# Expert tiles of 128 rows from tables made of the counts, with weights loaded for each tile

**Profile.** One profiled execution on the slowest core, in us unless ns is written; L12 is line 12 of the kernel. 1 busy time (PEld: TensorE's weight loads), 2 busy tenths in 40 slices (PEclk: granted clock), 3 DMA queues, 4 the chain that ended last, 5 costly groups with the idle time before them and its releaser, 6 DMA issues.

```text
span 443.9 us, 4509 instructions
## 1 busy us (share of the span) xinstructions
PE 324.8 (73%) x1242; PEld 186.2 (42%) x1242; DVE 322.8 (73%) x641; ACT 209.6 (47%) x323; POOL 324.5 (73%) x220
## 2 busy tenths in 40 slices
PE   0199752587879878798786987596449999999800
PEld 0155421233324333233322433253349988889800
DVE  6568748999999999999999999965682411112325
ACT  1014377335556664565755643126226555555601
POOL 5759702999999998899979999445767754555612
PEclk9999886599989998899989998898658999999965
DMA  4512919992899138991399846000122232544253
GB/s 93 108 24 85 419 43 236 379 387 73 266 380 314 57 67 256 324 368 39 94 324 366 270 125 222 31 1 31 54 73 69 72 102 66 173 133 142 68 169 115
DMA packets 44175, 73.48 MB, mean 166 GB/s; under 512 B 9481, under 2 KB 13899, under 8 KB 43510
## 3 DMA queue, kind: packets, MB, share of 16 engines
q1 hardware_dynamic: 40534, 67.57, 46.2%
q0 software_dynamic: 3040, 4.57, 3.5%
q10 hardware_dynamic: 576, 1.05, 0.6%
HBM read 62.20 MB, written 12.67 MB: 169 GB/s over the span
## 4 chain that ended last, share of the span: by engine, by line
PE 37%; DVE 27%; issue 13%; POOL 9%; ACT 8%; DMA 4%; SPq 1%; ACTq 0%; DVEq 0%; POOLq 0%; PEldq 0%
PE ps L1176 35%; DVE h_ring L1094 10%; POOL g_ring L542 6%; DVE ps L1081 4%; ACT a_ring L718 3%; DMA a_ring<-y_tok 2%; DVE tok L875 1%; POOL a_ring L534 1%; DVE h_ring L1163 1%; PE ps L1396 1%; DVE du L1067 1%; DVE ps L1065 1%; ACT dt L666 1%; POOL big L502 1%; DVE rstd L888 1%
## 5 line engine op out<-in xcount | busy, mean ns | idle before, releaser
L542 POOL TENSOR_TENSOR g_ring<-h_ring,big 128x1024 f32<-128x1024 f32 x64 | 149.2, 2356 | 12.6 <-DVE h_ring L1094 9.2
L1176 PE MATMUL ps<-g_ring,ident 128*128 128x512 f32 x256 | 129.2, 639 | 0.0
L1094 DVE TENSOR_TENSOR_SCAN h_ring<-a_ring,ps 128x1024 f32<-128x1024 f32 x40 | 90.8, 2280 | 0.8
L1176 PEld LDWEIGHTS ps<-g_ring,ident 128*128 128x128 f32 x256 | 52.7, 206 | 55.3 <-issue 48.1
L534 POOL TENSOR_TENSOR a_ring<-du,big 128x1024 f32<-128x1024 f32 x24 | 56.6, 2357 | 23.8 <-DVE du L1067 19.3
L1176 PE MATMUL ps<-split,sel 96*128 96x512 bf16 x112 | 38.0, 400 | 45.6 <-DVE h_ring L1094 40.2
L1094 DVE TENSOR_TENSOR_SCAN h_ring<-ps,a_ring 128x1024 f32<-128x1024 f32 x24 | 54.5, 2271 | 1.3 <-ACT ps L715 1.3
L715 ACT ACTIVATE ps<-dt,negA 128x1024 f32<-128x1024 f32 x24 | 26.8, 1117 | 55.5 <-DVE h_ring L1094 55.4
L1081 DVE TENSOR_TENSOR ps<-du,ps 128x1024 f32<-128x1024 f32 x40 | 48.0, 1214 | 1.7 <-PE ps L1176 1.5
L1176 PE MATMUL ps<-big 128*128 128x256 f32 (+2 forms) x184 | 46.7, 398 | 0.0
L1176 PEld LDWEIGHTS ps<-big,g_ring 128*128 128x128 f32 x376 | 44.9, 192 | 2.5
(11 more groups left out here) (191 smaller groups left out, 413.6 us busy)
## 6 DMA issues: line engine op xcount, KB each, us to landing
big<-bc_dram SPq DMA_DIRECT2D x88, 512.0 KB, 11.6
big<-in_W SPq DMA_DIRECT2D x30, 256.0 KB, 3.3
x_rows<-big SPq DMA_DIRECT2D x1, 3705.0 KB, 12.7
y_tok<-big SPq DMA_DIRECT2D x1, 2048.0 KB, 16.9
big<-x_rows SPq DMA_DIRECT2D x8, 195.0 KB, 2.5
big<-x_rows SPq DMA_DIRECT2D x8, 130.0 KB, 2.2
a_ring<-y_tok SPq DMA_DIRECT2D x4, 256.0 KB, 5.4
a_ring<-y_tok ACTq DMA_DIRECT2D x4, 256.0 KB, 6.3
```

The source lines that it names most:

```text
L542: v.tensor_tensor(g_ring[:, u % GU, :], h_ring[:, u % GU, :], row_slot(u, 1), ALU.mult)\
L1094: v.tensor_tensor_scan(h_ring[:, n % GU, :], decay, added, 0.0, ALU.mult, ALU.add)\
L1176: return v.matmul(out_ap, lhsT, rhs, start=start, stop=stop)
```

**Starting point.**

| | before |
|---|---|
| median of three runs | 443.57 us |
| the profiled execution: its time, its span | 445.65 us, 443.9 us |
| TensorE, VectorE, ScalarE, GpSimd busy over the span | 73%, 73%, 47%, 73% |
| TensorE busy between 340 and 410 us of the span | 70.00 us of 70 |
| granted TensorE clock, 310 to 330 us; 340 to 420 us | 0.67 and 0.50; 1.00 |
| VectorE: last normalisation before the second routing ends; that routing's first operation starts | 315.38 us; 319.20 us |
| VectorE: most of the routing's small operations, each | 0.16 to 0.24 us |
| GpSimd: start of the last scatter to `x_rows`, and of the first to `y_tok`; step from scatter to scatter | 344.23 us, 345.51 us; 1.28 us |
| rows of a 2-tile unit from `x_rows`, issue to landing (median) | 2.2 us |
| two loads of 256 KB weights, issue to landing (median of one) | 3.3 us |

**Task.**

```python
# N = 2048 tokens, d = 128, E = 8 experts of width 512, K = 2 choices, cap = 640 rows
def _moe(x, Wr, br, W1, b1, W2, b2):
    logits = xf @ Wr + br
    probs = jax.nn.softmax(logits, axis=-1)
    topk_p, topk_i = jax.lax.top_k(probs, K)
    topk_w = topk_p / (jnp.sum(topk_p, axis=-1, keepdims=True) + 1e-09)
    flat_e = topk_i.reshape(-1)
    one_hot = jax.nn.one_hot(flat_e, E, dtype=xf.dtype)
    pos = (jnp.cumsum(one_hot, axis=0) - one_hot)[jnp.arange(N * K), flat_e]
    keep = pos < cap
    ...
    slot = flat_e * cap + pos
    expert_in = jnp.zeros((E * cap, d), xf.dtype).at[slot_safe].set(xf[tok], mode='drop').reshape(E, cap, d)
    h = jax.nn.gelu(jnp.einsum('ecd,edf->ecf', expert_in, W1) + b1[:, None, :], approximate=False)
    expert_out = (jnp.einsum('ecf,efd->ecd', h, W2) + b2[:, None, :]).reshape(E * cap, d)
    contrib = expert_out[jnp.where(keep, slot, 0)]
    return jnp.zeros((N, d), xf.dtype).at[tok].add(contrib * w_norm[:, None])
```

**Change tried.** The eight fixed experts' units and the spare units become 40 units of one tile of 128 rows each: nine that are full after the first sequence, and 31 that hold what is left. Two tables (`fill_table`) say for each tile its expert and its first row; VectorE makes the first before the second routing, the second after the output of tile 2. SyncE reads the expert of each tile into a register, loads W1, W2 and b1 of that expert as one array (`W12`, 128 x 1028) and b2 broadcast over the partitions, into a ring of ten, and reads the row of each tile into a register for the load of its rows, into a ring of nine. `x_rows` loses the 256 spare rows of each expert, the slot of a row is expert * 640 + position, and the per-sequence base goes. One scatter of 128 rows to `y_tok` stands for each tile: 40 for 47.

```diff
-    FIRST = 2 * P
-    SPAN = CAP + FIRST
-    SPARE = NE * SPAN
+    SPARE = NE * CAP
     ROWS = SPARE + P
-    LATE = 2 * T // NSEQ
-    N_OVER = max(a + 2 * b for b in range(NE + 1) for a in range(NE + 1 - b)
-                 if a * (CAP - FIRST + 1) + b * (CAP - FIRST + P + 1) <= LATE)
-    UNITS = ([(e, 0, FIRST // P) for e in range(NE)] + [(e, FIRST, (CAP - FIRST) // P) for e in range(NE)]
-             + [(None, t, 1) for t in range(N_OVER)])
-    OB_RING, XB_RING = 8, 3
+    ST = CAP // P
+    LATE = T * TOPK // NSEQ
+    N_FULL = (LATE - NE * (P - 1) - 1) // P + 1
+    N_TILES = max(NE * ST, N_FULL + (LATE + NE * (P - 2)) // P + NE)
+    WIDTH = 2 * FF + FC
+    OB_RING, XB_RING, W_RING = 8, N_FULL, 10
+    PASSES = (range(N_FULL), range(N_FULL, N_TILES))
...
-            for e in range(NE):
-                wait_row_used(sp, ROWS_USED[3 + e - NS])
-                sp.dma_start(wts[e][:, 0:FF], W1[:, e, :]).then_inc(w_in[e], 16)
-                sp.dma_start(wts[e][:, FF:2 * FF], W2[:, e, :]).then_inc(w_in[e], 16)
+            def load_weights(q):
+                if q in (PASSES[0].start, PASSES[1].start):
+                    sp.wait_ge(table_ready, 1 + (q == PASSES[1].start))
+                e = sp.value_load(table[0:1, 0, q:q + 1], min_val=0, max_val=NE - 1)
+                if q >= W_RING:
+                    sp.wait_ge(out_psum, q - W_RING + 1)
+                    sp.wait_ge(out_copied, q - W_RING + 1)
+                sp.dma_start(wts[q % W_RING], W12[:, bass.ds(e, 1), :].rearrange("p a f -> p (a f)"))\
+                    .then_inc(w_in[q % W_RING], 16)
+                sp.dma_start(b2_ring[q % W_RING],
+                             b2[:, bass.ds(e, 1), :].rearrange("a b d -> a (b d)").broadcast_to([P, D]))\
+                    .then_inc(w_in[q % W_RING], 16)
 
             def load_rows(q):
-                e, s0, n = UNITS[q]
-                if q == 0:
-                    sp.wait_ge(scattered[0], 16 * TOPK * TPS)
-                if q == NE:
-                    sp.wait_ge(scattered[1], 16 * TOPK * TPS)
-                if q == OVER:
-                    sp.wait_ge(table_ready, 1)
+                for i, tiles in enumerate(PASSES):
+                    if q == tiles.start:
+                        sp.wait_ge(scattered[i], 16 * TOPK * TPS)
                 if q >= XB_RING:
                     sp.wait_ge(xeT_ready, q - XB_RING + 1)
                     sp.wait_ge(dest_ready, q - XB_RING + 1)
-                if q >= OVER:
-                    r0 = sp.value_load(over_i[0:1, 1, s0:s0 + 1], min_val=0, max_val=SPARE)
-                    rows = x_rows[bass.ds(r0, P), :]
-                else:
-                    rows = x_rows[e * SPAN + s0:e * SPAN + s0 + n * P, :]
-                sp.dma_start(xb[q % XB_RING][:, 0:n, :], rows.rearrange("(p t) c -> p t c", p=P))\
-                    .then_inc(rows_in[q % XB_RING], 16)
-
-            def load_over(t):
...
-            for q in range(len(UNITS)):
+                row = sp.value_load(table[0:1, 1, q:q + 1], min_val=0, max_val=SPARE)
+                sp.dma_start(xb[q % XB_RING], x_rows[bass.ds(row, P), :]).then_inc(rows_in[q % XB_RING], 16)
+
+            sp.wait_ge(g_ready, H_RING + NS * NPH)
+            for q in PASSES[0]:
+                load_weights(q)
+            for q in PASSES[0]:
                 load_rows(q)
-                if 0 <= q - 13 < N_OVER:
-                    load_over(q - 13)
+            LEAD = 6
+            for q in PASSES[1][:LEAD]:
+                load_weights(q)
+            for q in PASSES[1]:
+                load_rows(q)
+                if q >= PASSES[1].start + 2 and q - 2 + LEAD < N_TILES:
+                    load_weights(q - 2 + LEAD)
...
+            def count_tiles(i):
+                own.link(v.tensor_tensor(above_edge[:, :, :], totals[:, :, None].broadcast_to([P, NE, ST]),
+                                         edge[:, None, i, :].broadcast_to([P, NE, ST]), ALU.is_gt))
+                return v.tensor_reduce(tiles_of[:, i, :], above_edge[:, :, :], AX.X, ALU.add)
+
+            def fill_table(i, counts, first):
...
+                own.link(v.tensor_tensor_scan(end, not_first[:, :, 1], counts, 0.0, ALU.mult, ALU.add))
+                own.link(v.tensor_tensor(begin, end, counts, ALU.subtract))
...
+                own.mark(v.tensor_tensor(in_, by_t(end), by_e(it), ALU.is_gt))
+                own.link(v.tensor_tensor(other, by_t(begin), by_e(it), ALU.is_le))
+                own.link(v.tensor_tensor(in_, in_, other, ALU.mult))
+                own.link(v.tensor_tensor(other, in_, by_t(row0), ALU.mult))
+                own.link(v.tensor_reduce(tile_row[:, ts], other, AX.X, ALU.add))
...
+                own.mark(v.tensor_copy(table[:, 0, ts], tile_e[:, ts]))
+                v.tensor_copy(table[:, 1, ts], tile_row[:, ts]).then_inc(table_ready, 1)
...
             for g in range(NG // 2, NG):
                 normalise(g)
+            dve.wait_ge(totals_read, 1)
+            fill_table(0, tiles_of[:, 0, :], None)
             for r in range(1, len(ROUTED)):
                 router(r)
...
+            for tiles in PASSES:
+                for q in tiles[:2]:
+                    destinations(q)
+                for q in tiles:
+                    output(q)
+                    if q == 2:
+                        dve.wait_ge(totals_read, 2)
+                        own.link(v.tensor_tensor(tiles_of[:, 1, :], tiles_of[:, 1, :], chosen[:, :], ALU.subtract))
+                        fill_table(1, tiles_of[:, 1, :], chosen[:, :])
+                    if q + 2 in tiles:
+                        destinations(q + 2)
...
             def hidden(q):
-                n = UNITS[q][2]
                 pe.wait_ge(xeT_copied, q + 1)
                 wait_weights(pe, q)
                 for f in range(FC):
                     if q > 0:
                         pe.wait_ge(hid_ready, FC * (q - 1) + f + 1)
-                    mm(bank(f)[:, 0:n * P], w1_of(q)[:, f * P:(f + 1) * P], xeT[q % 2][:, 0:n * P]).then_inc(hid_psum, 1)
+                    mm(bank(f)[:, 0:P], w1_of(q)[:, f * P:(f + 1) * P], xeT[q % 2]).then_inc(hid_psum, 1)
...
+            for tiles in PASSES:
+                for q in tiles[:2]:
+                    rows_in_(q)
+                hidden(tiles[0])
+                for q in tiles:
+                    if q + 2 in tiles:
+                        rows_in_(q + 2)
+                    if q + 1 in tiles:
+                        hidden(q + 1)
+                    outputs(q)
```

More of the change, by code:

```diff
@@ L52, in tower_kernel @@
     NE = Wr.shape[1]
-    FF = W1.shape[2]
+    FF = W12.shape[2] * D // (2 * D + 1)
     FC = FF // P
@@ L56, in tower_kernel @@
     CAP = -(-5 * T * TOPK // (4 * NE))
-    FIRST = 2 * P
-    SPAN = CAP + FIRST
-    SPARE = NE * SPAN
+    SPARE = NE * CAP
     ROWS = SPARE + P
-    LATE = 2 * T // NSEQ
-    N_OVER = max(a + 2 * b for b in range(NE + 1) for a in range(NE + 1 - b)
-                 if a * (CAP - FIRST + 1) + b * (CAP - FIRST + P + 1) <= LATE)
-    UNITS = ([(e, 0, FIRST // P) for e in range(NE)] + [(e, FIRST, (CAP - FIRST) // P) for e in range(NE)]
-             + [(None, t, 1) for t in range(N_OVER)])
-    WIDEST = max(n for _, _, n in UNITS)
-    OB_RING, XB_RING = 8, 3
-    OVER = 2 * NE
+    ST = CAP // P
[5 more added lines that the diff above has]
+    PASSES = (range(N_FULL), range(N_FULL, N_TILES))
+    FAR_ROW = float(2 * ROWS)
     HALF = 512
@@ L82, in tower_kernel @@
     ROUTED = (range(TPS), *(range(j, j + TPG) for j in range(TPS, NT, TPG)))
-    N_LOADS = 14
-    assert ROWS % P == 0 and CAP % P == 0 and FIRST == 2 * P and NSPLIT * NS == 32 and N_OVER <= NE
+    N_LOADS = 12
+    assert W12.shape[2] == WIDTH and LATE % P == 0 and ROWS % P == 0 and CAP % P == 0 and NSPLIT * NS == 32
     x_rows = nc.dram_tensor("x_rows", [ROWS, D + 2], F32, kind="Internal").ap()
@@ L163, in tower_kernel @@
         xT = [big[:, 15, i * HALF:(i + 1) * HALF] for i in range(2)]
-        ZW = ROWS * (D + 2) // P // 3
-        zero = big[:, 4:14, :].rearrange("p a b -> p (a b)")[:, 0:ZW]
+        zero = big[:, 4:14, :].rearrange("p a b -> p (a b)")[:, 0:ROWS * (D + 2) // P]
         flat = big[:, :, :].rearrange("p a b -> p (a b)")
         z2 = flat[:, 0:NT * (D + 2)].rearrange("p (j c) -> p j c", c=D + 2)
[L169 to L181, removed]
+        o0 = 3 * L
+        wts = [flat[:, o0 + i * WIDTH:o0 + (i + 1) * WIDTH] for i in range(W_RING)]
+        o1 = o0 + W_RING * WIDTH
+        b2_ring = [flat[:, o1 + i * D:o1 + (i + 1) * D] for i in range(W_RING)]
+        o2 = o1 + W_RING * D
+        xb = [flat[:, o2 + i * (D + 2):o2 + (i + 1) * (D + 2)] for i in range(XB_RING)]
+        o3 = o2 + XB_RING * (D + 2)
+        xeT = [flat[:, o3 + i * P:o3 + (i + 1) * P] for i in range(2)]
+        hid = [g_ring[:, i, 0:FC * P].rearrange("p (f c) -> p f c", f=FC) for i in range(2)]
+        ob_v = du[:, :, :].rearrange("p a b -> p (a b)")
+        ob = [ob_v[:, i * D:(i + 1) * D] for i in range(OB_RING)]
```

(185 more changed lines are left out.)

58 lines of the change are left out of this document (12 added, 46 removed).

**Effect.** Change in run time: +8.7%.

The kernel takes 483.0 us (median of 4 runs, 481.0 to 485.15) where the kernel before takes 443.47 us beside it: 1.0865 times as long, 95% interval 1.0824 to 1.0906. The profiled execution took 481.0 us, its span is 479.2 us.

A forecast was written before the change was run, and what follows sets the result against it. It took SyncE's queue as the limit, 2.81 us a tile against TensorE's 1.91: second-pass rows near 361 us, 25 tiles at 2.81, last matmul at 440, 21 us later than before, the rest unchanged at 24.5; predicted 463 us, 452 to 472.

The forecast's parts named there:

- The queue as the limit: SyncE's queue, two register reads and three loads a tile, needs 1.10 + 0.52 + 1.19 = 2.81 us against TensorE's 1.91.
- TensorE would not suffer from single tiles: Among the experts, a one-tile unit takes TensorE 1.91 us; seven tiles fewer would save 13.4 us if it stayed the limit.
- The first rows near 336 us: At the first pass, nine weight pairs keep SyncE's queue until 334 us; first rows land near 336, 6.5 us later than before.
- nine pairs of weight loads: Before the first rows, nine weight pairs of about 1.65 us each keep SyncE's queue until 334 us.
- the forecast's 319: The first table is there at about 319 us, in VectorE's gap before the second routing.
- The second table near 348 us: Between the passes, the second table follows the output of tile 2, at about 348 us.
- The sum: Last rows at about 437 us, last matmul at 440, 21 us later than before; the rest stays at 24.5 us.
- the forecast had 361: After the second table six more weight pairs take 10 us; the second pass's first rows land near 361 us.
- the last rows, 1.10 us apart: At the second pass's end, after 25 tiles at 2.81 us, the last rows at 1.10 us arrive by about 437 us.

**Why the prediction was right in its mechanism and wrong in its size.**

**The main cause.** The kernel is slower because the weights are now loaded for every tile through the one queue that also loads the rows. With the weights loaded once, at addresses given as constants, and all else of the change kept, the kernel took 431.5 us, against 445.1 for the kernel before and 483.0 with the change. Tables and single tiles, seven fewer than before, gain 3%; the loads per tile lose 51.5 us.

For these inputs only 29 of the 40 tiles hold tokens: in the list of constants that two runs used in place of the tables, the last 11 entries point at the spare rows behind the last expert. These tiles load weights like the others. At 2.82 us of the queue each, that is about 31 us, an estimate; no run left them out.

**The queue as the limit: right.** The forecast was that SyncE's queue would need 2.81 us a tile, for two register reads and three loads, against TensorE's 1.91. Measured in the second pass, the 31 later tiles, were 2.82 us for one such round with nothing waited for, and 2.91 us as the mean of 24 rounds. With the weights cut to a quarter of their bytes the undisturbed round stayed at 2.82 us; with the registers replaced by constants and the bytes cut, three loads took 1.42 us and a tile 2.04. So about half of the queue's time goes with the addresses in registers, not with the loads. In the second pass of the change the queue itself waited 0.2 us.

**TensorE would not suffer from single tiles: right.** With the weights loaded once a tile takes 1.89 us from transpose to transpose, where the one-tile unit before took 1.91.

**The first rows near 336 us: wrong, and this is the step that failed.** The forecast had nine pairs of weight loads keep the queue until 334 us and then added a landing of about 2 us, as rows landed in the kernel before (median 2.2). The issue came at 334.29 us as said, but the landing took 8.03 us: 9 * (514 + 64) KB had been issued in front of it from 317.84 us on, and the DMA engines were 0.95 to 1.00 busy from 320 to 340 us. Tile 0 started at 342.36. The forecast counted what the loads cost the queue that issues them, and not what they cost the engines that move them. With a quarter of the weights' bytes, and the issue at 333.34, the start came at 337.06, near the forecast; with all the bytes and constants for the registers the issue came at 328.91 and the start at 344.07. The same was missed at the second pass: six pairs of weights stood in front of its first rows, which landed after 5.65 us instead of 2.3.

That the issue time came out is partly luck. The first table was written at 316.8 us, 2 us before the forecast's 319, and the weight pairs stood 1.85 us apart instead of 1.65; over nine pairs the two misses cancel.

The Trainium skill, DMA: Bandwidth & Descriptors, section Anatomy of one DMA, gives about 2.0 us fixed plus the bytes at 436 GB/s for one DMA on the path that GpSimd issues; for 65 KB that would be an estimate of 2.2 us. On SyncE's queue, which that fit is not for, the row loads with the weights loaded once come near it (1.9 us median); behind a burst of weights they do not, and there the measured 8.03 us decides.

**The second table near 348 us: 9 us too early.** It was written at 356.8 us: 6.4 us of the delay come from the late tile 0, the rest from the stretch between the start of tile 0 and the table, 14.4 us where the forecast had 12. VectorE's timeline, kernel after (start us, us, instruction), from the output of tile 2 to the table's last write:

```profile
352.00 0.29 DVE L1122 TENSOR_TENSOR du<-ps,big 128x128 f32<-128x128 f32 x1 [1.10 <-PE ps L1153]
352.21 0.15 DVE L1131 TENSOR_TENSOR tiles_of<-tiles_of,chosen 128x8 f32<-128x8 f32 x1
...
354.07 0.42 DVE L957 TENSOR_TENSOR inside<-inside 128x248 f32<-128x248 f32 x1
...
356.59 0.17 DVE L965 CAST table<-tile_row 128x31 int32<-128x31 f32 x1
```

From that output to the last write it takes 4.8 us. Seven of the table's operations work on 248 elements a partition and take 0.40 to 0.42 us, where most of the routing's small operations took 0.16 to 0.24. The queue stood still for 13.3 us until it was there, so a later table moves the second pass with it.

**The sum.** The first rows of the second pass landed at 373.95 us where the forecast had 361, 13.0 us later: 6.4 from the late tile 0, 2.4 from tile 0 to the table, 0.8 from the issue of six pairs and the rows (11.5 us for 10.7), and 3.4 from the landing. From there to the end of TensorE's work the forecast had 79 us and it took 81.2. (TensorE stood still for 10.7 us between the passes, where the forecast had some 6.) The rounds took 2.91 us for 2.81, and the forecast let the last rows, 1.10 us apart, set the end, though TensorE takes 1.91 us a tile: its last four tiles took 7.8 us after the last wait for rows. Together that is the 15.1 us between the forecast end of TensorE's work, 440, and the 455.1 at which the chain leaves it. The forecast's own terms give 464 us (443.57 + 20.6), 1 us above the 463 that it stated. The profiled executions, 445.65 and 481.0 us, differ by 35.4 us, the medians of 443.5 and 483.0 by 39.5; where these 4 us lie no trace shows.

**What the forecast did not price at all: how near the second limit lay.** With constants in place of the registers the queue had time to spare, 15.5 us of waits for ring buffers in the second pass, and yet a tile took 2.43 us, with the DMA engines 0.92 to 1.01 busy between 400 and 420 us. With a quarter of the bytes as well it took 2.04. Cutting the bytes alone gave 6.8 us and taking out the registers alone 9.3; both together gave 35.4.

**What to carry to other kernels.**

Before weights go from resident to fetched per tile, price a tile on each carrier apart: the time from issue to issue of the queue, register reads included, and its bytes at the rate that the busy DMA engines show. A small load that others wait for lands late when large loads were issued into the same queue before it, so its landing is to be read from a stretch with the same traffic. Issuing first what the consumer needs first, or giving the weights a queue of their own, would be the things to try; neither was run here. Where two limits lie close together, removing one shows little; here only the run that removed both showed what they cost.

**What the runs showed of the hardware.**

- A register read in front of a load cost SyncE's queue more than the load. Three loads and two reads took 2.82 us, three loads with constant addresses 1.42 us, so a read, with all that an address in a register brings, came to about 0.7 us and a load to about 0.5 (estimates from these two rounds).
- Each tile moves 514 KB of weights, and 193 KB of rows, bias and results beside them. Without register reads this kept the 16 DMA engines 0.92 to 1.01 busy from 400 to 420 us, at 288 to 347 GB/s. The Trainium skill, DMA: Bandwidth & Descriptors, section Issuing engines are not separate DMA queues, says that the sequencer's time to initiate a DMA is usually small against the DMA itself. Counted by the tile it was not so here: 2.82 us of issue with the register reads, against 2.43 us a tile in all without them.
- TensorE ran at half its clock after each of the two long stops. In the kernel after, the granted clock was 0.50 (1.2 GHz) from 320 to 340 us, in which TensorE hardly worked, and still 0.50 from 342 to 347 us, after it had started. After the stop from 363.3 to 374.0 us it was 0.50 from 374 to 377 us and 1.00 (2.4 GHz) from 378 to 450 us. From the first transpose of that pass to the transpose of its fourth tile it took 5.22 us, against 3.57 us with the weights loaded once, where TensorE came to this pass without a stop: the gap cost 1.65 us more than its own length.
